# Dropping two stage barriers of a gated block kernel, and running one batch's attention tiles beside the other's feed-forward tiles

## What was changed

Both barriers ahead of stage 3 go. Stage 1 goes by batch: the codes of groups 2 and 3 (`a_round`, `a_codes`) are made after the feed-forward of batch 0, and the weight products 5 to 14 come behind the transposes of the quantised weights. The feed-forward of batch 0 (8 tiles) runs alone; that of batch 1 runs inside the causal attention of batch 0, one tile of each per turn, with three PSUM banks (5, 6 and 7) where the stage alone has eight. All 20 expert blocks that were split by GpSimd alone are now split after that, in batch 1's turn; before, 14 of them were split beside the causal attention of batch 0. Buffers are laid out anew, loops with a counter are unrolled, and the loads of x and the weights come in another order.

```diff
         (GpSimd)
+            for g in range(GB):
+                a_codes(g)
+            for g in range(GB, NG):
+                a_rsqrt(g, 1.0 + LN_EPS, LN_EPS ** 2, 1)
+            for g in range(GB, NG):
+                a_add_b2(g)
+            hidden_rstd(0)
+            hidden_rstd(1)
+            for t in range(TB):
+                row_codes(t)
+                if t + 2 < TB:
+                    hidden_rstd(t + 2)
             for g in range(GB):
                 c_rsqrt(0, g)
-            stage_end(pool, END_2)
+            for g in range(GB, NG):
+                a_codes(g)
+            hidden_rstd(TB)
+            for t in range(TB, NT):
+                if t + 1 < NT:
+                    hidden_rstd(t + 1)
+                row_codes(t)
...
-                if b == 0:
-                    split_alone(0, ALONE)
-                else:
+                if b:
                     y, last_turn = b - 1, b == B
                     for g in range(GB):
                         d_rsqrt(y, g, 0)
+                    if not last_turn:
+                        pool.wait_ge(f_fin, NT)
+                        split_alone(0, 5)
...
-                        split_alone(ALONE, ALONE + 2)
+                        split_alone(5, 8)
                         for g in range(GB):
                             add_bias(y, g)
-                        split_alone(ALONE + 2, ALONE + 4)
+                        split_alone(8, 13)
...
+                    else:
+                        split_alone(13, 17)
                     for g in range(GB):
                         d_rsqrt(y, g, 3)
                     if not last_turn:
-                        split_alone(ALONE + 4, EARLY * EBLK)
+                        split_alone(17, EARLY * EBLK)
...
         (ScalarE, stage 1)
+            for n in range(15, 19):
+                su_copy(n)
+            for g in range(GB, NG):
+                a_relu_of(g)
+            for n in range(5, 15):
+                su_copy(n)
+            for g in range(GB):
                 a_copy(g, "qT", lambda c: q1T[:, g, :, :].rearrange("p c n -> p (c n)"), 1, a_qT)
-            stage_end(act, END_1)
+            copy_inverse(0)
...
         (ScalarE, causal attention of batch 0)
                 for i in range(TB):
-                    c_tile(b, i)
+                    t = TB + i - 2
+                    c_exponential(b, i)
+                    if y < 0 and i >= 1:
+                        square(t + 1)
+                    c_copy_pT(b, i)
                     if y < 0:
+                        if i == 0:
+                            copy_qT(GB + 1, 7)
+                            copy_inverse(1)
+                            gelu(TB)
+                        elif i == 1:
+                            gelu(TB + 1)
+                        else:
+                            if t > TB:
+                                copy_q2T(t - 1)
+                            gelu(t + 2)
+                            scale_row(t)
                         continue
...
         (VectorE)
+            a_round(0)
+            a_round(1)
+            a_inverses(0)
+            a_to_stream(2)
+            a_to_stream(3)
...
+            first_row(0)
+            for t in range(TB):
+                hidden_row(t)
             c_moments_of(0, 0)
+            finish(TB - 2)
+            finish(TB - 1)
+            dve.drain()
             c_moments_of(0, 1)
             c_normalise(0, 0)
             c_normalise(0, 1)
-            finish(NT - 2, 0)
-            finish(NT - 1, 1)
-            stage_end(dve, END_2)
+            a_round(2)
+            a_round(3)
+            a_inverses(1)
...
                 for i in range(TB):
                     c_tile(b, i)
                     if y < 0:
+                        if i == 1:
+                            first_row(TB)
+                        elif i:
+                            hidden_row(TB + i - 2)
                         continue
...
                 c_attended(b, TB - 1)
+                if y < 0:
+                    hidden_row(NT - 2)
+                    hidden_row(NT - 1)
+                    finish(NT - 2)
+                    finish(NT - 1)
+                    dve.drain()
...
         (TensorE, c_tile)
                 if i + 1 < TB:
                     c_score(b, i + 1)
+                t = TB + i - 2
+                if b == 0 and t > TB:
+                    transposes(t - 1)
+                if b == 0 and i:
+                    first_layer(t + 2)
                 pe.wait_ge(c_pT, TB * b + i + 1)
...
+                        elif i > 2:
+                            second_layer(TB + i - 3)
...
+                if y < 0:
+                    for t in range(NT - 3, NT):
+                        transposes(t)
+                        second_layer(t)
```

More of the change, by code:

```diff
@@ new lines, in gated_blocks_kernel @@
+        scale1, inverse1, inverse_rest = small_v[0:3]
+        top, total, sx1 = (v.rearrange("p (g j) -> p g j", g=NG) for v in small_v[3:6])
+        wscale, wscale_inv, wscale_127, ysum, ysq, neg_mean, rstd2, vmax, sx2, outscale, w_abs, w_sum = (
+            v[:, 0:2] for v in small_v[6:18])
+        graw, minus_magic = small_v[18][:, 0:4], small_v[18][:, 8:9]
+        raw_names = ["W", "Wq1", "Wk1", "Wq2", "Wv1", "Wk2", "Wv2", "Wv1T", "WT", "Wq1T", "Wk1T", "Wq2T"]
+        K2T, A2, bias_rows, ones, *raw_v = carve([DC * B * C, DC * B * C, P, P] + [DC * D] * 8, first_rest_v)
@@ L218, in gated_blocks_kernel @@
[L218 to L222, removed]
+        ctx_s = sb1("ctx_s", [C, B, D])
+        ctxT = sb1("ctxT", [P, DC, B, C])
+        Wb_s = sb1("Wb_s", [P, D])
+        tq = sb1("tq", [C, B, D])
+        tqT = sb1("tqT", [P, B, DC, C])
+        b1_s = sb1("b1_s", [1, H])
+        b1_rest = sb1("b1_rest", [1, H])
+        b1_parts = sb1("b1_parts", [1, 3, H], BF16)
@@ L464, in gated_blocks_kernel, with su_bank, hidden_banks, qT_bank @@
         LATE = (E - 1 - EARLY) * EBLK
-        ALONE = EARLY * EBLK - 6
         SU_TRANSPOSED = {1: "W", 5: "Wq1", 6: "Wk1", 7: "Wq2", 8: "Wv1"}
+        SU_ORDER = (0, 1, 2, 3, 4, 15, 16, 17, 18, 5, 6, 7, 8, 9, 10, 11, 12, 13, 14)
+        su_at = {n: at for at, n in enumerate(SU_ORDER)}
+        R0, R1 = TB, NT
+        def su_bank(n):
+            return 6 + su_at[n] % 2
+        def hidden_banks(t):
+            first = 2 * (t % 2) if t < TB else 5
+            return ps[:, first:first + 2, :]
+        def qT_bank(t):
+            return bank16(4 + t % 2 if t < TB else 7)
+        def y_bank(t):
+            return bank(6 + t % 2 if t < TB else 7)
         block = stack.enter_context(nc.Block())
@@ L642, in _, with a_codes, hidden_rstd, row_codes @@
                                    ).then_inc(su_rounded, 1)
[L644 to L656, removed]
+            def a_codes(g):
                 pool.wait_ge(a_rounded, g + 1)
                 pool.tensor_scalar(q1[:, g, :, :], h1[:, g, :, :], -MAGIC, 1.0, ALU.add, ALU.mult).then_inc(a_q, 1)
-            stage_end(pool, END_1)
-            def hidden_rstd(t, u):
-                wait_alone(pool, f_sq, t + 1)
+            def hidden_rstd(t):
+                u = t % 2
+                pool.wait_ge(f_sq, t + 1)
                 rsqrt(rstd2[:, u:u + 1], ysq[:, u:u + 1], 1.0 / H, LN_EPS, minus_half[:, 0:1], f_rstd)
+            def row_codes(t):
+                u = t % 2
+                pool.wait_ge(f_scaled, t + 1)
+                pool.tensor_scalar(q2[:, u, :], v2[:, u, :], -MAGIC, 1.0, ALU.add, ALU.mult).then_inc(f_q, 1)
             def c_rsqrt(b, g):
@@ L876, in _, with copy_qT, copy_inverse @@
                 act.drain().then_inc(a_relu, 1)
-            for n in range(5, 15):
-                su_copy(n)
-            act.wait_ge(in_b1, 16)
-            act.activation(b1_parts[:, 0, :], b1_s, ACT.Copy).then_inc(b1_high, 1)
+            def copy_qT(g, k):
+                act.wait_ge(a_qT_psum, g - GB + 1)
+                act.activation(q1T[:, g, :, :].rearrange("p c n -> p (c n)"), bank16(k), ACT.Copy).then_inc(a_qT, 1)
+            def copy_inverse(b):
+                act.wait_ge(a_inverseT_psum, b + 1)
+                act.activation(inverseT[:, b * TB * P:(b + 1) * TB * P], bank16(6)[0:9, :], ACT.Copy
+                               ).then_inc(a_inverseT, 1)
+            act.wait_ge(in_gates, 32)
+            act.activation(gates[:], graw, ACT.Tanh).then_inc(gates_made, 1)
+            su_copy(0)
+            su_copy(1)
+            su_copy(3)
+            for g in range(GB):
+                a_copy_hT(g)
+            act.wait_ge(in_b1, 16)
+            act.activation(b1_parts[:, 0, :], b1_s[:], ACT.Copy).then_inc(b1_high, 1)
+            act.wait_ge(in_w12, 32)
+            act.activation(t1_s.rearrange("p a b -> p (a b)"), w1_s.rearrange("p a b -> p (a b)"), ACT.Abs,
+                           accum_out=w_abs[:, 0:1])
+            act.activation(t2_s.rearrange("p a b -> p (a b)"), w2_s.rearrange("p a b -> p (a b)"), ACT.Abs,
+                           accum_out=w_abs[:, 1:2])
```

(221 more changed lines are left out.)

283 lines of the change are left out of this document (117 added, 166 removed).

## What the kernel has to compute

```python
# x: (2, 1024, 256); ctx: (2, 77, 256). Four gated residual blocks:
x = x + tanh(g_xattn[0]) * relu(softmax(ln(x) @ tq.T) @ ctx @ W.T + b)      # tq = ctx @ W.T + b
x = x + tanh(g_ffn[0]) * L0_ffn(ln(x))
x = x + tanh(g_xattn[1]) * L1_xattn(ln(x), ctx)                              # causal attention, then more
x = x + tanh(g_ffn[1]) * L1_ffn(ln(x))                                       # 8 experts, top 2

def L0_ffn(x):                       # hidden size 1024, both layers quantised
    h = layernorm(x, ln1_g, ln1_b)
    h = bitlinear(h, w1, b1)         # rows rounded to 8-bit codes, weights to -1, 0, 1
    h = gelu(h)
    h = layernorm(h, ln2_g, ln2_b)
    return bitlinear(h, w2, b2)

def L1_xattn(inputs, ctx):
    att = causal_attention(inputs)
    norm = layer_norm(att + inputs)
    norm2 = layer_norm(cross_attention(ctx, queries=att) + norm)
    ff = leaky_relu(norm2 @ W1 + b1) @ W2 + b2
    return relu(layer_norm(ff + norm2))
```

## The kernel as it stood

| | |
|---|---|
| time, median of 3 | 779.57 us (778.37 to 783.99) |
| the profiled execution: time, span | 781.4 us, 779.7 us |
| mean granted TensorE clock | 0.822 of full speed |
| busy PE / DVE / ACT / POOL | 566.3 / 484.9 / 291.5 / 307.7 us |

### One profiled run, no edit

How to read it: one execution, slowest core, us unless ns; L and a number is a source line. 1 busy time by engine, 2 the same in 40 slices (tenths; PEclk the granted TensorE clock), 3 DMA queues, 4 the chain that set the end, 5 groups by cost and what they waited for, 6 DMA issues and landing times.

```text
span 779.7 us, 13877 instructions
## 1 busy us (share of the span) xinstructions
PE 566.3 (73%) x4079; PEld 401.6 (52%) x4136; DVE 484.9 (62%) x1192; ACT 291.5 (37%) x624; POOL 307.7 (39%) x275
## 2 busy tenths in 40 slices
PE   2972256666588969699782724558999999999991
PEld 1861213333255636457461424347777878787760
DVE  4697846777722239826979775882655656565551
ACT  1755265656634214231341321302443443434430
POOL 3208322222269811540424334331355445445431
PEclk9995555657689998899975855557999999999997
DMA  8400100000014400110022013231222322222324
GB/s 282 167 0 1 55 0 1 0 0 0 1 54 162 149 13 0 55 55 1 11 98 81 28 54 108 58 110 41 43 44 42 55 41 44 46 46 42 51 26 128
DMA packets 33043, 42.78 MB, mean 55 GB/s; under 512 B 5382, under 2 KB 29162, under 8 KB 32971
## 3 DMA queue, kind: packets, MB, share of 16 engines
q1 hardware_dynamic: 25515, 31.90, 12.2%
q0 software_dynamic: 7488, 10.39, 8.3%
HBM read 32.88 MB, written 11.47 MB: 57 GB/s over the span
## 4 chain that ended last, share of the span: by engine, by line
PE 52%; DVE 17%; issue 8%; ACT 8%; POOL 5%; DVEq 4%; DMA 3%; ACTq 1%; POOLq 1%; SPq 1%
PE ps L2069 14%; PE ps L1662 11%; PE ps L2077 7%; PE ps L2079 5%; PE ps L1882 3%; PE ps L1813 3%; POOL q L671 3%; ACT EWS L911 2%; DVE stats L1106 2%; PE ps L1820 2%; DVE acc L1316 2%; PE ps L1808 2%; ACT EWS L900 1%; DVE acc L1307 1%; DVE acc L1114 1%
## 5 line engine op out<-in xcount | busy, mean ns | idle before, releaser
L2069 PE MATMUL ps<-xT,EWS 128*128 128x128 bf16 x1872 | 159.2, 223 | 5.4 <-DVE xT L1573 4.2
L2069 PEld LDWEIGHTS ps<-xT,EWS 128*128 x1872 | 132.5, 100 | 43.0 <-issue 7.9
L1085 ACT ACTIVATE hid<-ps,expert_b 128x128 f32<-128x128 f32 x312 | 85.0, 383 | 109.6 <-PE ps L2069 109.5
L778 POOL DMA_INDIRECT sum_rows<-rows_out,dst_now x39 | 69.2, 1773 | 113.6 <-DVE src_now L1583 91.7
L2077 PE MATMUL ps<-EWS,hid 128*128 x263 | 99.7, 382 | 2.0 <-DVE hid L1592 1.6
L2079 PE MATMUL ps<-EWS,hid 128*128 x312 | 85.5, 274 | 3.9 <-issue 1.3
L1573 DVE COPY xT<-ps 128x512 bf16<-128x512 bf16 x39 | 16.5, 423 | 78.5 <-PE ps L2053 78.5
L601 POOL TENSOR_SCALAR rstd<-moments 128x4 f32<-128x4 f32 x28 | 6.8, 243 | 123.5 <-DVEq L1110 122.9
L769 POOL DMA_INDIRECT rows_in<-split_rows,src_now x39 | 41.6, 1068 | 34.1 <-DVE src_now L1583 23.4
L1592 DVE TENSOR_TENSOR hid<-hid 128x1024 bf16<-128x1024 f32 x39 | 47.9, 1228 | 2.9
L671 POOL TENSOR_SCALAR q<-EWS 128x1024 bf16<-128x1024 f32 x16 | 19.4, 1210 | 71.0 <-ACT EWS L911 71.0
(11 more groups left out here) (270 smaller groups left out, 1197.0 us busy)
## 6 DMA issues: line engine op xcount, KB each, us to landing
stage_in<-in_L_ffn_W_dram SPq DMA_DIRECT2D x32, 512.0 KB, 3.3
res<-in_x_dram SPq DMA_DIRECT2D x4, 512.0 KB, 8.1
split_rows<-EWS SPq DMA_DIRECT2D x4, 512.0 KB, 5.2
sum_rows<-res SPq DMA_DIRECT2D x4, 512.0 KB, 4.2
EWS<-in_L_ffn_w_dram SPq DMA_DIRECT2D x1, 1024.0 KB, 9.2
stage_in<-in_L_ffn_w_dram SPq DMA_DIRECT2D x1, 1024.0 KB, 11.4
rows_in<-split_rows,src_now POOLq DMA_INDIRECT x39, 2.8
sum_rows<-rows_out,dst_now POOLq DMA_INDIRECT x39, 3.8
```

Source lines behind the costliest of these rows:

```text
L778: pool.indirect_dma_start(out=sum_rows, out_offset=bass.IndirectOffsetOnAxis(ap=dst_now[:, u:u + 1], axis=0), in_=rows_out[:, u, :], in_of ...
L1085: last = act.activation(hid[:, v, m * P:(m + 1) * P], bank(2 + 2 * v + m // 4)[:, (m % 4) * P:(m % 4 + 1) * P], ACT.Gelu_apprx_tanh, bias= ...
L2069: last = pe.matmul(dst, lhsT, rhs, start=(n == 0), stop=(n == len(terms) - 1))
```

## Expected

Stage 1 was taken as bound by VectorE, the feed-forward by a chain across engines, batch 0's attention by TensorE. 15 + 54 - 8 - 29 - 17 - 3 = 12 us, plus 2 for a barrier, gave 765.5 us, range 750 to 781.

## Measured

Run time went up by 0.82%.

The changed kernel takes 787.72 us (median of 8 runs, 783.2 to 788.19), the kernel before 780.82 us in the same set (8 runs, 778.37 to 783.99). The ratio is 1.0082, 95% interval [1.0058, 1.0107]: slower by 0.8%, where 765.5 us had been forecast.

What follows compares the result with a forecast made beforehand.

Steps and rivals of the forecast that it cites:

- Stage 1 shorter by 15 us: Before the feed-forward: two roundings (11.7 us) and the barrier leave the path, ten weight products precede ScalarE's code copies; 15 us gained.
- Eight tiles of the feed-forward less: Feed-forward alone: eight tiles, at about 6.8 us a tile in a chain across engines, leave this stage; 54 us gained.
- 8 us for batch 0's norm: End of batch 0's feed-forward: its last tile must finish before moments, rstd and normalising; about 8 us formerly hidden, lost.
- 2 us for the second barrier: Stretch of the feed-forward alone: the second barrier goes, 2 us gained, added to the sum of 12 us.
- Joint turns of attention and feed-forward, 29 us more: Batch 0's causal attention: each turn carries a feed-forward tile, about 3 us of TensorE and 5.5 of VectorE; 29 us lost.
- 17 for the last two tiles: End of the joint turns: two tiles run with nothing beside them, VectorE rows, then ScalarE, GpSimd and TensorE; 17 us lost.
- the early turns go by VectorE: Joint turns: VectorE paces the early ones at 8 us instead of 3 to 4, TensorE the late ones.
- GpSimd has room beside batch 1 ... 3 us: Batch 1's turn: 14 moved expert blocks, over 3 us each, fit GpSimd; some rstd steps wait behind a split, 3 us lost.
- The way to the other side: Joint turns: in-order streams put both chains in sequence, some 13 us over six turns, adding 24: 790 us; slower given 0.10.

## Afterwards

### Why the prediction was wrong

The kernel was forecast to become 14 us faster (765.5 us) and became 6.9 us slower (787.72 against 780.82). The main cause is that 14 blocks of expert weights, which GpSimd had split into halves while VectorE was mostly idle (14 of 67.6 us busy), are now split where it is busy most of the time. Beside a split, VectorE's instructions with both large inputs in SBUF, and its scaling from SBUF to SBUF, stand still for much of their time. With this move alone in the kernel before, it took 800.59 us against 780.29, 20.3 us more. The second cause is the exchange of activation tables on ScalarE: with Relu in place of gelu in batch 1's feed-forward tiles, so that no table changes, the changed kernel took 772.98 us, 14.7 less. Each of the two is larger than the 6.9 us lost. With both taken away it took 750.70.

- **Stage 1 shorter by 15 us.** The number was right: the first VectorE row of the feed-forward came at 94.2 us instead of 109.0. The two roundings taken off the path, priced at 11.7 us, are the larger part. But rounding also began 3.9 us earlier (59.7 instead of 63.6), which the forecast did not name, and from the last codes to the first row it took 19.9 us as against 19.8, so the barrier that went and the weight products that came made no difference together. That it came out at 15 is in part luck.
- **Eight tiles of the feed-forward less, against 8 us for batch 0's norm, in the open now, and 2 us for the second barrier: net 48 us.** Right in kind, too small by 8: the stretch fell by 56.1 us. From one row pass to the next a tile now takes 5.6 us on the mean (94.21 to 133.75 over seven), before 6.7 (108.95 to 209.02 over fifteen). In the trace after, the chain runs through VectorE's three passes alone; in the one before it went from scaling over codes, transposes and the first layer to the gelu. The change lets TensorE issue the first layer of a later tile ahead of the transposes that wait for GpSimd, and unrolls the loops; which of the two made it was not tried. The way from the last row pass to the attention grew by 4.4 us (10.6 to 15.0), where 8 less 2 had been forecast. The conflict with GpSimd is in this stretch too: where GpSimd makes codes beside it, the multiplication by rstd takes some 1.95 us instead of 1.28, and that costs 4.9 us of the 54.5.
- **Joint turns of attention and feed-forward, 29 us more, and 17 for the last two tiles.** The causal attention of batch 0, with the feed-forward of batch 1 in it, grew by 56.4 us instead of 46. The last two tiles were right: from the last attention product to the moments of batch 1 it takes 17.2 us more (0.9 before, 18.1 now). The step that failed is the price of a turn, built from VectorE's passes and TensorE's matmuls alone: the eight turns grew by 39.6 us instead of 29 (from 45.6 to 85.2), to 10.7 us each on the mean instead of 9.3. ScalarE's exponential and gelu need different tables, so each turn also pays two loads of 1.28 us, 16 in all. Without them (Relu for gelu) this stretch measured 110.6 us, where the forecast comes to 67.6 + 46 = 113.6, and the turns 9.0 us each. Nor do the early turns go by VectorE, as forecast: the chain of the turns has 0.3 us of VectorE in the first and none behind it, it alternates between ScalarE and TensorE. The Trainium skill, ScalarE: Activation LUTs, "What ACT_TABLE_LOAD costs", gives about 1283 ns for the load, which is this trace's number, and about 1380 ns more for a drain. This trace shows no such gap: the activation ahead of a load ended at 209.52 us and the one behind it began at 210.84. The 16 loads take 20.5 us, and the kernel without them gained 14.7; the rest went into ScalarE's waits (ahead of the gelu's place they rose from 11.2 to 15.8 us, ahead of the squares from 3.1 to 8.0). The granted clock of the stretch also differs, 0.98 before, 0.86 after and 0.89 without the loads, and the attention's matmuls in it were busy 4.1 us longer than before, 1.2 without the loads; how much of this lies in the chain was not measured apart.
- **"GpSimd has room beside batch 1 ... 3 us".** This is the step that turned the sign. The forecast priced the moved splits by GpSimd's queue, as rstd steps that come late behind a split. Room was there and the rstd steps did come late by little, as argued: VectorE's idle time ahead of the multiplication by rstd is 0.5 us in both traces. But the stretch in which batch 1's attention runs beside the rest of batch 0 grew from 114.6 to 135.0 us, because that multiplication went from a mean of 685 ns to 1403, 24 of them, and its neighbours likewise. When 14 of the 20 splits were replaced by fills that only write, and took no less of GpSimd's time, the mean was 480 ns, the stretch 112.6 us and the kernel 764.54. The Trainium skill, SBUF — State Buffer, "Who interferes with whom", states the rule: a VectorE instruction with two SBUF inputs contends with a GpSimd instruction that reads SBUF, not with one that only writes it. The trace agrees: beside splits the form with one operand from PSUM stayed at 484 ns. This rule does not cover the scaling with one large input, in SBUF, which grew too, to 1304 ns from the 408 that it takes without a split beside it, and which the fills held up as well (1.77 us for one). The profile before already held the sign: in this stretch 685 ns for an instruction that takes 480 unhindered, 24 times, and 996 for one that takes 408, 8 times. That is 9.6 us lost to the 6 splits that stood there, 1.6 each; for 14 more it gives 22 us, an estimate close to the 20.4 measured.
- **The way to the other side.** The forecast named, as what could make the kernel slower, turns that cost both chains in sequence, 13 us a turn and 790 us. The total came near this, but not for this reason alone. In the later turns the chain does go through the gelu and the scaling of a row and then through the exponential and the scores, one behind the other, at 10.7 us a turn on the mean, the table loads included. This put 10.4 us on the forecast; the splits put 17.4 on it.

With the gains of 14.7 and 56.1 us and the losses of 56.4, 20.4 and 0.5, what remains is 6.5 us of loss; the medians differ by 6.9. That the kernel with fills in place of splits, at 764.54 us, comes close to the 765.5 forecast is chance: the turns cost 10.4 us more and the feed-forward alone 8 us less than forecast.

### What to carry to other kernels

Work moved to an engine "with room" is priced by what its use of SBUF does to the neighbour, not by its queue: look in the trace for the same VectorE instruction at two durations, and put GpSimd's SBUF-reading passes beside stretches where VectorE is idle or reads from PSUM. Two chains woven tile by tile on ScalarE pay a table load at every change between functions of different tables; count those changes per turn before merging loops (weaving in larger pieces would have fewer of them, which was not tried here). A move off a stretch that GpSimd did not limit gives nothing back there (67.6 us with and without the splits) and costs in full where it lands.

### What the runs showed of the hardware that was not expected

- GpSimd wins the conflict almost entirely: in batch 1's stretch its subtraction took 2.13 us before and 2.17 us after, its cast 1.12 and 1.14 us (means), while VectorE's instruction went to more than double its mean.
- A table load costs ScalarE 1.283 us with no pause on either side.
- A GpSimd fill of 128x1024 bf16 takes 0.95 us and leaves a VectorE instruction with two SBUF inputs at its unhindered 480 ns, but holds up a scaling from SBUF to SBUF with one large input (1.77 us instead of some 0.4).
- One GpSimd pass of 1.04 us, the codes of a row tile, beside a VectorE multiplication of 128x1024 f32 with two SBUF inputs makes it 1.94 to 2.10 us instead of 1.28.
